# Last experts of a four-phase block network: biases through planes of ones, and a down product in plain fp32

**Profile.** One profiled execution on the slowest core, in us unless ns is written; L12 is line 12 of the kernel. 1 busy time (PEld: TensorE's weight loads), 2 busy tenths in 40 slices (PEclk: granted clock), 3 DMA queues, 4 the chain that ended last, 5 costly groups with the idle time before them and its releaser, 6 DMA issues. The chain is left out here.

```text
span 4353.0 us, 63685 instructions
## 1 busy us (share of the span) xinstructions
PE 2621.8 (60%) x16874; PEld 2215.1 (51%) x16875; DVE 2897.0 (67%) x6650; ACT 1255.5 (29%) x2476; POOL 1626.0 (37%) x1855
## 2 busy tenths in 40 slices
PE   4666666656752969999923443425262535338999
PEld 2555454545541559999912432424251424237888
DVE  6666676676678977777748576766758585854222
ACT  2222222222223037777711212121211121222332
POOL 1321322232237035555443434434343434363443
PEclk9766666666665579999956666757575757667999
DMA  1101101101103024444320202011020202061221
GB/s 50 39 0 38 38 0 38 38 0 38 38 7 117 0 72 130 126 126 127 101 83 4 54 14 44 25 33 36 22 52 6 58 0 58 0 105 47 67 67 45
DMA packets 137559, 211.45 MB, mean 49 GB/s; under 512 B 33927, under 2 KB 99897, under 8 KB 137480
## 3 DMA queue, kind: packets, MB, share of 16 engines
q0 software_dynamic: 39168, 101.51, 9.1%
q1 hardware_dynamic: 98312, 109.14, 8.3%
HBM read 143.64 MB, written 71.63 MB: 49 GB/s over the span
## 5 line engine op out<-in xcount | busy, mean ns | idle before, releaser
L1272 POOL DMA_INDIRECT b_sb_X<-rows_b,b_sb_own x264 | 276.4, 1047 | 237.0 <-POOL b_sb_own L1269 209.4
L1754 POOL DMA_INDIRECT c_sb_e<-slot_rows,c_sb_ownslots x288 | 307.0, 1066 | 101.8 <-issue 85.5
L247 PE MATMUL c_ps<-c_sb_ident,c_sb_nb 128*128 128x128 f32 x192 | 49.5, 408 | 473.8 <-DVE c_sb_nb L240 346.1
L2108 PE MATMUL c_ps<-c_sb_WO,c_sb_t 128*128 128x192 f32 x128 | 50.3, 486 | 463.2 <-DVE c_sb_t L1954 463.2
L1371 PE MATMUL b_ps<-b_sb_W,b_sb_xk 128*128 x1320 | 283.4, 345 | 35.6 <-issue 35.0
L247 PEld LDWEIGHTS c_ps<-c_sb_ident,c_sb_nb 128*128 128x128 f32 x192 | 33.3, 207 | 487.4 <-DVE c_sb_nb L240 357.0
L125 PE MATMUL c_ps<-c_sb_pk,c_sb_W 128*128 128x512 f32 x960 | 268.8, 430 | 14.0 <-DVE c_sb_pk L277 14.0
L2108 PEld LDWEIGHTS c_ps<-c_sb_WO,c_sb_t 128*128 128x128 f32 x128 | 26.1, 249 | 483.2 <-DVE c_sb_t L1954 466.6
L582 DVE SCALAR_TENSOR_TENSOR a_sb_acc<-a_sb_xin,a_sb_cols,a_sb_acc 128x992 f32<-128x992 f32 x216 | 245.0, 1180 | 12.7 <-ACT a_sb_acc L741 12.2
L1532 DVE TENSOR_TENSOR d_sb_hl<-d_ps,d_sb_hh 128x768 fp32r<-128x768 f32 x66 | 63.2, 958 | 272.7 <-ACT d_sb_hh L1515 272.7
L1371 PEld LDWEIGHTS b_ps<-b_sb_W,b_sb_xk 128*128 128x128 f32 x1320 | 219.0, 190 | 43.0 <-issue 42.9
(11 more groups left out here) (379 smaller groups left out, 8267.0 us busy)
## 6 DMA issues: line engine op xcount, KB each, us to landing
slot_rows<-b_sb_y SPq DMA_DIRECT2D x264, 96.0 KB, 1.6
a_sb_xin<-x SPq DMA_DIRECT2D x18, 780.0 KB
rows_b<-a_sb_xs SPq DMA_DIRECT2D x16, 768.0 KB, 3.7
bw_stage<-b_w SPq DMA_DIRECT2D x36, 256.0 KB
base<-a_sb_hb SPq DMA_DIRECT2D x16, 384.0 KB, 2.3
c_sb_hb<-base SPq DMA_DIRECT2D x16, 384.0 KB, 8.5
rows_d<-c_sb_hb SPq DMA_DIRECT2D x16, 384.0 KB, 2.9
rows_d<-c_sb_yh SPq DMA_DIRECT2D x16, 384.0 KB
```

Of the source, the lines that this page charges most:

```text
L247: nc.tensor.transpose(ps[:, b0, g * P:(g + 1) * P], src[:, g, 0:P], ident[:, :])
L1272: nc.gpsimd.indirect_dma_start(X[j][:, 0:6, :].rearrange("p a n -> p (a n)").bitcast(F32), None, io["rows_b"], bass.IndirectOffsetOnAxis(o ...
L1754: nc.gpsimd.indirect_dma_start(ye[u][r], None, io["slot_rows"], bass.IndirectOffsetOnAxis(own_slots[u][:, r:r + 1], 0), bounds_check=P * B ...
L2108: nc.tensor.matmul(out, t1[u][:, tok], WO[:, 0, :], start=True, stop=False)
```

**Starting point.**

- median of 3 runs: 4356.47 us (4355.32 to 4359.14)
- profiled execution: 4354.76 us, its span 4353.0 us
- granted TensorE clock, whole span: 0.723 of full speed
- routing of the last phase, first DMA to the loop's block: 3883.4 to 3945.9 us
- block loop of the last phase: 3945.9 us to the end, 66 blocks
- granted clock from 3980 to 4300 us: 1.00
- starts of the up products of two successive blocks: 4199.86 and 4205.68 us, 5.82 us apart
- GpSimd's scatter `out<-d_sb_y`, 4040 to 4353 us: x54, mean 1014 ns
- GpSimd's gather `d_sb_X<-rows_d`, 4040 to 4353 us: x49, mean 1046 ns
- 128x512 weight subtraction on GpSimd in routing: x21, 27.0 us busy, mean 1314 ns

**Computes.**

```python
h = h + _L1_ffn_ref(_layernorm(h, axis=-1), ...)   # B=128, T=62, E=192, N_EXP=4, H=768

def _L1_ffn_ref(x, Wg, bg, W1, b1, W2, b2):
    gate_logits = jnp.einsum('bte,en->btn', x, Wg) + bg
    top = jnp.argmax(gate_logits, axis=-1)
    h = jax.nn.gelu(jnp.einsum('bte,neh->nbth', x, W1) + b1[:, None, None, :], approximate=False)
    y = jnp.einsum('nbth,nhe->nbte', h, W2) + b2[:, None, None, :]
    onehot = jax.nn.one_hot(top, N_EXP, dtype=x.dtype)
    return jnp.einsum('nbte,btn->bte', y, onehot)
```

**Patch.** The spare rows of the second part of the activations' fifth pass hold ones, so the up bias rides in rows of the low weights `W1[..., 1, 1, ...]` and the separate bias pass is gone; X becomes 640 columns wide, with a fourth transpose. The down weights `W2` stay unsplit fp32 and are loaded by one DMA ahead of the routing's own loads; the hidden rows are kept in fp32 by one ScalarE copy, and the down product is one plain fp32 product for each chunk. The down bias comes from `BD` by one fp32r pass of the plane of ones. The one-hot `own_row` and `pick`, and VectorE's subtraction `hl`, are gone. Twelve single-row pieces with the biases are split behind the weight pieces in the routing, with ScalarE's and GpSimd's copies.

```diff
--- before.py
+++ after.py
@@ -1411,42 +1411,40 @@
     HE = HID // E
     HC = HE // P
     HH = HE // 2
+    ONE = D2
     with ExitStack() as ctx:
         sb = lambda n, shape, dt=F32: ctx.enter_context(nc.sbuf_tensor(f"{pre}_sb_{n}", shape, dt))
         sig = lambda n, per=1, step=1: Signal(nc, stack, f"{pre}_{n}", per, W_, step)
         row_ids, table = sb("rowids", [P, blocks], I32), sb("table", [1, blocks // W_ * BlockExperts.ROW], I32)
-        own_row = sb("ownrow", [64, blocks])
         W1 = sb("W1", [P, 2, 2, E, HE], F32R)
-        W2 = sb("W2", [P, 2, E, HC, D], F32R)
-        BR = sb("BR", [64, HE + D], F32R)
-        stage = sb("stage", [E, HE + D])
-        routing(nc, stack, io, pre, E, 1, blocks, row_ids, table, own_row, [
+        W2 = sb("W2", [P, E, HC, D])
+        BD = sb("BD", [P, E, D], F32R)
+        cleared, weights = stack.new(f"{pre}_cleared"), stack.new(f"{pre}_weights")
+        nc.vector.memset(BD[:, :, :].bitcast(F32), 0.0).then_inc(cleared, 1)
+        nc.scalar.wait_ge(cleared, 1)
+        nc.sync.dma_start(W2[:, :, :, :].rearrange("p e c n -> p (e c n)"), io["d_w2"].rearrange("p a n -> p (a n)")
+                          ).then_inc(weights, 16)
+        routing(nc, stack, io, pre, E, 1, blocks, row_ids, table, None, [
             (io["d_w1"].rearrange("p a n -> p (a n)"), W1[:, 0].rearrange("p a e n -> p (a e n)"),
-             W1[:, 1].rearrange("p a e n -> p (a e n)")),
-            (io["d_w2"].rearrange("p a n -> p (a n)"), W2[:, 0].rearrange("p e c n -> p (e c n)"),
-             W2[:, 1].rearrange("p e c n -> p (e c n)"))], False)
+             W1[:, 1].rearrange("p a e n -> p (a e n)"))], False,
+            [(io["d_bias"][e:e + 1, c * HH:(c + 1) * HH], W1[ONE:ONE + 1, 1, 1, e, c * HH:(c + 1) * HH],
+              W1[ONE + 32:ONE + 33, 1, 1, e, c * HH:(c + 1) * HH], ONE) for e in range(E) for c in range(2)]
+            + [(io["d_bias"][e:e + 1, HE:HE + D], BD[ONE:ONE + 1, e, :], BD[ONE + 32:ONE + 33, e, :], ONE) for e in range(E)])
         ident, ident_r = sb("ident", [P, P]), sb("identr", [P, P], F32R)
-        pick = [sb(f"pick{j}", [64, P], F32R) for j in range(W_)]
-        X = [sb(f"X{j}", [P, 3 * D], F32R) for j in range(W_)]
+        X = [sb(f"X{j}", [P, 3 * D + ONE], F32R) for j in range(W_)]
         own = [sb(f"own{j}", [P, 1], I32) for j in range(W_)]
-        pk = [sb(f"pk{j}", [P, 3, P], F32R) for j in range(2)]
-        h = [sb(f"h{j}", [P, HE]) for j in range(2)]
-        hh, hl = ([sb(f"{n}{j}", [P, HE], F32R) for j in range(2)] for n in ("hh", "hl"))
+        pk = [sb(f"pk{j}", [P, 4, P], F32R) for j in range(W_)]
+        h, hk = ([sb(f"{n}{j}", [P, HE]) for j in range(2)] for n in ("h", "hk"))
         y = [sb(f"y{j}", [P, D]) for j in range(2)]
         ps = ctx.enter_context(nc.psum_tensor(f"{pre}_ps", [P, 8, 512], F32))
-        consts, identity, setup = (stack.new(f"{pre}_{n}") for n in ("consts", "identity", "setup"))
-        split = stack.new(f"{pre}_split")
-        owned, picked = sig("owned"), sig("picked")
+        identity, setup = (stack.new(f"{pre}_{n}") for n in ("identity", "setup"))
+        owned = sig("owned")
         gathered = [Signal(nc, stack, f"{pre}_gathered{j}", 1, 1, 16) for j in range(W_)]
         scattered = sig("scattered", 1, 16)
-        x_t, x_c, up, gelu, h_t, h_h, h_l = (
-            sig(n, per) for n, per in (("xt", 1), ("xc", 1), ("up", 1), ("gelu", 2), ("ht", 1), ("hh", 1), ("hl", 1)))
+        x_t, x_c, up, gelu, h_t, h_c = (
+            sig(n, per) for n, per in (("xt", 1), ("xc", 1), ("up", 1), ("gelu", 2), ("ht", 1), ("hc", 1)))
         down, summed = sig("down"), sig("summed")
         block = ctx.enter_context(nc.Block())
-
-        @block.sync
-        def _(sp):
-            sp.dma_start(stage[:, :], io["d_bias"]).then_inc(consts, 16)
 
         @block.gpsimd
         def _(pool):
@@ -1465,11 +1463,9 @@
                         pool.wait_ge(scattered.sem, scattered.now(it, m - W_))
                         pool.sem_inc(stack.passed, 1)
                     nc.gpsimd.tensor_copy(own[j][:, :], row_ids[:, bass.ds(it * W_ + m, 1)]).then_inc(owned.sem, 1)
-                    nc.gpsimd.tensor_copy(pick[j][:, :], own_row[:, bass.ds(it * W_ + m, 1)].to_broadcast([64, P])
-                                          ).then_inc(picked.sem, 1)
                     pool.wait_ge(owned.sem, owned.now(it, m))
                     pool.sem_inc(stack.passed, 1)
-                    nc.gpsimd.indirect_dma_start(X[j][:, :].bitcast(F32), None, io["rows_d"],
+                    nc.gpsimd.indirect_dma_start(X[j][:, 0:3 * D].bitcast(F32), None, io["rows_d"],
                                                  bass.IndirectOffsetOnAxis(own[j][:, :], 0), bounds_check=ROWS - 1,
                                                  oob_is_err=False).then_inc(gathered[j].sem, 16)
                 m = u - 3
@@ -1489,9 +1485,7 @@
 
         @block.scalar
         def _(act):
-            act.wait_ge(consts, 16)
-            act.wait_ge(setup, W_ + 1)
-            nc.scalar.copy(BR[0:E, :], stage[:, :]).then_inc(split, 1)
+            act.wait_ge(setup, W_)
 
             def step(it, u, there):
                 if there(u):
@@ -1504,50 +1498,42 @@
                 m = u + 1
                 if there(m):
                     act.wait_ge(x_t.sem, x_t.now(it, m))
-                    if not among_first(it, m, 2):
-                        act.wait_ge(up.sem, up.now(it, m - 2))
-                    nc.scalar.copy(pk[m % 2][:, :, :], ps[:, 0, 0:3 * P].rearrange("p (a n) -> p a n", a=3)).then_inc(x_c.sem, 1)
+                    if not among_first(it, m, W_):
+                        act.wait_ge(down.sem, down.now(it, m - W_))
+                    nc.scalar.copy(pk[m % W_][:, :, :], ps[:, 0, :].rearrange("p (a n) -> p a n", a=4)).then_inc(x_c.sem, 1)
                 m = u - 1
                 if there(m):
                     act.wait_ge(h_t.sem, h_t.now(it, m))
                     if not among_first(it, m, 2):
                         act.wait_ge(down.sem, down.now(it, m - 2))
-                    nc.scalar.copy(hh[m % 2][:, :].rearrange("p (b n) -> p b n", b=2), ps[:, 3:5, 0:HH]).then_inc(h_h.sem, 1)
+                    nc.scalar.copy(hk[m % 2][:, :].rearrange("p (b n) -> p b n", b=2), ps[:, 3:5, 0:HH]).then_inc(h_c.sem, 1)
 
             passes(act, blocks, step, -1, 1)
 
         @block.vector
         def _(dve):
             for j in range(W_):
-                nc.vector.memset(X[j][:, :].bitcast(F32), 0.0).then_inc(setup, 1)
-            nc.vector.memset(BR[:, :].bitcast(F32), 0.0).then_inc(setup, 1)
-            dve.wait_ge(split, 1)
-            nc.vector.tensor_tensor(BR[32:32 + E, :], stage[:, :], BR[0:E, :].bitcast(F32), ALU.subtract
-                                    ).then_inc(split, 1)
+                nc.vector.memset(X[j][:, :].bitcast(F32), 0.0).then_inc(cleared, 1)
+            dve.wait_ge(cleared, 1 + W_)
+            for j in range(W_):
+                nc.vector.memset(X[j][:, 3 * D:3 * D + ONE:32].bitcast(F32), 1.0).then_inc(setup, 1)
 
             def step(it, u, there):
-                m = u - 1
-                if there(m):
-                    dve.wait_ge(h_h.sem, h_h.now(it, m))
-                    nc.vector.tensor_tensor(hl[m % 2][:, :].rearrange("p (b n) -> p b n", b=2), ps[:, 3:5, 0:HH],
-                                            hh[m % 2][:, :].rearrange("p (b n) -> p b n", b=2).bitcast(F32),
-                                            ALU.subtract).then_inc(h_l.sem, 1)
                 m = u - 2
                 if there(m):
                     dve.wait_ge(down.sem, down.now(it, m))
                     dve.wait_ge(gathered[m % W_].sem, gathered[m % W_].now(it, m // W_))
                     if not among_first(it, m, 2):
                         dve.wait_ge(scattered.sem, scattered.now(it, m - 2))
-                    nc.vector.tensor_tensor(y[m % 2][:, :], ps[:, 5, 0:D], X[m % W_][:, 2 * D:3 * D].bitcast(F32), ALU.add
+                    nc.vector.tensor_tensor(y[m % 2][:, :], ps[:, 5, 0:D], X[m % W_][:, 0:D].bitcast(F32), ALU.add
                                             ).then_inc(summed.sem, 1)
 
-            passes(dve, blocks, step, -1, 2)
+            passes(dve, blocks, step, 0, 2)
 
         @block.tensor
         def _(pe):
             pe.wait_ge(identity, 3)
-            pe.wait_ge(setup, W_ + 1)
-            pe.wait_ge(split, 2)
+            pe.wait_ge(weights, 16)
             experts = BlockExperts(pe, pre, table, E)
 
             def step(it, u, there):
@@ -1558,47 +1544,41 @@
                     pe.wait_ge(x_c.sem, x_c.now(it, u))
                     if not among_first(it, u, 1):
                         pe.wait_ge(gelu.sem, gelu.now(it, u - 1))
-                    for n, (a, hlw, part) in enumerate(((0, 0, 0), (0, 1, 0), (1, 0, 0), (2, 0, 1), (2, 1, 1))):
+                    for n, (a, hlw, part) in enumerate(((0, 0, 0), (0, 1, 0), (1, 0, 0), (2, 0, 1), (3, 1, 1))):
```

(32 more changed lines are left out.)

**Forecast.** TensorE bounds the block loop before; after, GpSimd's serial loop stops the gain at 5.2 us. 4356.5 - 39 (loop) + 4 (routing) = 4321.5; predicted 4322 us, 4305 to 4339 in 8 of 10 cases.

**Outcome.** The edit saved 0.69% of the run time.

| | before | after |
|---|---|---|
| median | 4355.9 us (4350.26 to 4359.14, 4 runs) | 4325.57 us (4321.01 to 4329.5, 4 runs) |
| ratio | | 0.9931, 95% interval 0.9914 to 0.9949 |
| span of the profiled execution | 4353.0 us | 4327.3 us |
| TensorE's granted clock from 4000 to 4250 us | 1.00 | 1.00 |
| the same from 4270 to 4280 us | 1.00 | 0.83 |

A forecast was written before the change was run, and what follows sets the result against it.

The forecast's parts named there:

- TensorE's step: Block loop: TensorE, never idle, sets the step of 5.82 us; its own work falls to 4.95 us, alone worth 56 us.
- GpSimd's serial chain: Block loop: scatter, landing, copy, gather and a gap allow 5.05 to 5.4 us, taken as 5.2; 39 us saved.
- the routing: Ahead of the block loop: load delay and fewer subtractions about cancel; bias rows and memsets add some 4 us.
- plain fp32 for the down product: TensorE's down product: twelve records need 1.75 us, 0.42 us less than the eighteen fp32r passes.
- The biases: TensorE's step: the up bias leaves, saving 0.55 us; a fourth transpose adds about 0.10 us.
- The gap from gather to scatter: GpSimd's loop: 0.68 to 1.2 us before, estimated at 0.3 to 0.65 us with y early.
- the wait for a scatter to land: GpSimd's loop: 1.59 us after the scatter, counted as part of the serial loop.
- The 2.36 MB load: Ahead of the loop: loading the unsplit weights delays the routing tables by some 8 us.
- nine fewer subtractions: Routing, VectorE's chain: nine of 21 subtractions of 1.31 us disappear, giving back about the load's 8 us.
- the twelve bias rows and the longer memsets: Ahead of the loop: the twelve bias rows and VectorE's added memsets cost some 4 us.
- The rival for a slower kernel: GpSimd's loop already at its floor near 5.8 us, routing costs 8 us, TensorE's clock drops: about 4368 us; slower 0.04.

**Why the forecast time was right, though its sum for TensorE was not.**

The measured 4325.6 us lies 4 us above the forecast of 4322. The forecast had three parts: TensorE's step falls from 5.82 to 4.95 us; GpSimd's serial chain stops the gain near 5.2 us; the routing gives back about 4 us. The second held nearly, and as it sets the step, it hid that the first was made up of wrong terms. The third held in its sum, with its terms off both ways. That all this came within 4 us is in part luck.

**The main cause of the measured gain.** The kernel before added its biases by passes over 64 rows between passes over 128 rows. On either side of the up bias passes TensorE's weight loads sat idle for 0.25 us, and around the down bias they started 0.29 us apart instead of 0.11. The change carries the biases in passes over 128 rows, so they are gone. With nothing but the bias passes widened from 64 to 128 rows, zeros in the added ones, TensorE's work of a step fell from 5.82 to 5.13 us, the stretch from the loop's first transpose to the end from 398.3 to 362.1 us, and the time to 0.9915 of before. The full change gave 362.4 us there and 0.9931. What drops out is a switch, not work: of the 132 weight loads of the up bias over 64 rows only 66, the first of each pair, had idle time ahead of them, and so had the transposes' load over 128 rows behind each pair. There were four such switches in a step, which makes 0.17 us for one. The Trainium skill, TensorEngine Tiling (Array Packing), section Key Properties, says of these modes: "Changing tiling mode (not just tile) drains the TensorE". The trace agrees by the 0.25 us on each side of the 64-row passes, and none at 128 rows.

The load itself is hardly shorter for half the rows: 186 ns beside 188 for the up bias, 182 beside 192 for the down bias. The Trainium skill, TensorE: Matmul & The Clock Gate, section LDWEIGHTS (loading the stationary operand), says that the time of a load goes by its columns and not by its rows; these rows agree within 10 ns.

**TensorE's terms: the step of the forecast that failed.** It put 0.42 us of the saving down to plain fp32 for the down product, by holding 12 records of 0.146 us, 1.75 us in all, against a stretch of 2.17 us for the eighteen fp32r passes. Both sides were off. The stretch ended with the switch to the 64-row bias pass, which isn't the passes' price: by the chain of waits they take 1.99 us, 0.18 less. And the twelve fp32 records take 1.95 us, 0.20 more than the 1.75 carried over from another phase. The down product changed alone left the step at 5.78 us and the kernel at 0.9987 (0.9977 to 0.9997) of before. Plain fp32 is worth 0.04 us a step, not 0.42. The biases were forecast to give 0.45 us net, by the 0.55 us from the up bias pass to the transposes less 0.10 for a fourth transpose; the down bias was counted as nothing. They give 0.99 us, the difference that is left when the fp32 product's 0.04 is taken off:

| TensorE's work of a step | us |
|---|---|
| before | 5.82 |
| bias passes over 128 rows instead of 64 (measured alone) | -0.69 |
| up bias folded into the fifth pass (two records of 128 rows, 4183.53 to 4183.89 us) | -0.36 |
| a fourth transpose: four take 0.30 us, three at 128-row neighbours 0.22 | +0.08 |
| plain fp32 down product (measured alone) | -0.04 |
| sum, and measured after the change where no gather is awaited | 4.81, 4.79 |

Two errors of opposite sign, 0.38 us too much and 0.54 too little, left 4.95 forecast against 4.79 measured. It also means that the forecast's account of why the kernel gets faster was largely wrong: without the fp32 product it would have got about as fast.

**GpSimd's chain: right in mechanism and nearly in size.** The chain scatter, landing, copy of the row ids, gather, scatter was priced at 5.05 to 5.4 us, taken as 5.2; the step became 5.31 us. The gap from gather to scatter shrank to 0.30 us, the lower end of what was estimated, and the time from copy to gather stayed at 0.90 us idle without the one-hot plane. But the wait for a scatter to land grew from 1.59 to 1.86 us, which was carried over unchanged. The scatter now starts 0.30 us behind the gather instead of about 1.1. The longer wait goes with that: in the kernel before with 128-row bias passes the gap is 0.31 us and the wait 1.8 us on average; with plain fp32 alone the gap is 0.9 us and more, and the wait 1.59. That the two then share the DMA engines is my reading, and no run isolates it. The forecast took 0.62 us from each of 63 steps, 39 us, and the loop gave 35.9; this too is near in part by luck. The starts of the up products show 49 steps that save 0.50 us each, 24 us in all, and fifteen at the two ends, where TensorE runs at its own 4.8 to 5.1 us, that save 14 us; one step of 9.48 us gives 3.7 us back.

That this chain, and not TensorE, sets the step was shown by freeing the gather from the wait for the scatter: the step fell to TensorE's 4.79 us and the loop by another 31.1 us. So the change frees 67 us of TensorE (398.3 - 331.3 for the whole stretch), and the kernel keeps 36; the other 31 are lost to GpSimd's waits, some 5 of them in the one step of 9.48 us. Exchanging the two transfers was meant to show the same and did not (361.9 us for the stretch); its timeline has the gather behind the wait for y instead, but by itself that run could not tell the cause.

**The routing: right in its sum, not in its terms.** The 2.36 MB load ahead of the six small tables was forecast to cost 8 us at the start, nine fewer subtractions on GpSimd to give about that back, and the twelve bias rows and the longer memsets to cost 4. Measured from the last router result, the first use of the tables came 6.0 us later and the first transpose 4.8 us later. The kernel with only the down product changed has the load and the fewer subtractions but no bias rows. There the stretch from the first use of the tables to the finished row ids took 48.5 us instead of 57.2, so the subtractions gave 8.7 us back. With the bias rows it took 55.1 us, 6.6 more, and from the row ids to the first gather the longer memsets cost another 1.0 us. So the bias rows and memsets cost 7.6 us, not 4, and the load 6.0, not 8. With the load behind the tables 4.7 us came back.

**The rival for a slower kernel** was that GpSimd was already at its floor near 5.8 us and that TensorE's gaps would lower its clock in places. The floor was not there: GpSimd's chain ran at 5.31 us. Exchanging the transfers in the kernel before changed nothing (1.0007, 0.9995 to 1.0019), so TensorE alone held that kernel. The lower clock came once. From 3980 to 4250 us it was granted 1.00, though TensorE was idle for 5% of that. After the wait of 2.79 us for one gather it fell to 0.50, which is 1.2 GHz instead of 2.4, for about 3.4 us, and the twelve fp32 records then took 3.31 us instead of 1.82. With the gap itself that step took 9.48 us instead of 5.31.

**What to carry to other kernels.**

A small pass over fewer rows between full ones is dearer than its columns say; look for idle time "issue" ahead of the weight loads on both sides, and pad it to the neighbours' rows, or fold it into spare rows, before cutting passes. Price a group of passes by the chain of waits, not from its first start to the start of the next kind, and split a combined change into its terms on the chip even when the total fits. When an engine is freed, write down the serial chain of every other engine with its DMA landings: here GpSimd's stood 0.5 us under the bound, took half the gain, and was opened by one 128x1 tile.

**What the runs showed of the hardware.**

- Passing between 128-row and 64-row matmuls left TensorE's weight loads idle for 0.25 us on each side of the up bias passes at a granted clock of 1.00; over a step with two such places the four switches cost 0.69 us in all.
- After a gap of 2.79 us TensorE's granted clock fell from 1.00 to 0.50 for about 3.4 us, and work that takes 1.82 us at 1.00 took 3.31. The gaps of 0.3 us in the other steps left it at 1.00.
- One plain fp32 product of 128x128 by 192 columns, two records, costs 0.325 us, three fp32r passes of the same shape 0.332 us (1.95/6 and 1.99/6).
- A scatter by row ids from GpSimd holds the engine for 1.02 us and is seen to have landed 2.6 us after its start; an engine that waits for it before its next transfer pays that each time.
